# Third attention of an eight-core kernel: where the landmark scores and the slab's Q stand

## What was changed

Landmark scores and the slab's Q leave the front of the block. The scores are made behind the products of round 1, with their maxima on VectorE in round 1, their exponent on ScalarE in round 2, and their normalisation on VectorE in round 4. The slab's Q is made behind the products of the last round, into banks 0 and 1, and ScalarE copies it out there, ahead of its last copy of the products. The first chunk's maxima are turned (`rows_turn(0)`) ahead of units 8 and 9, in place of behind them.

```diff
--- before.py
+++ after.py
@@ -645,7 +645,6 @@
                         row_copy(0)
                         row_maximum(8)
                         row_maximum(9)
-                        landmarks_max()
                         for h in range(ROUNDS):
                             if h + 5 < ROUNDS:
                                 row_maximum(2 * h + 10)
@@ -656,6 +655,8 @@
                             if h % 4 == 0 and h >= 4:
                                 z_copy(h // 4 - 1)
                             if h == 1:
+                                landmarks_max()
+                            if h == 4:
                                 landmarks_norm()
                             if h == 2:
                                 nc.vector.tensor_reduce(pick[:, :, :], ident.rearrange("p (g a c) -> p a c g", g=4, a=2), AX.X, ALU.add)\
@@ -677,17 +678,17 @@
                             after(act, z_tr, c)
                             nc.scalar.copy(zall[:, c, :, :], z_bank(c)[:, 2 * P:4 * P].rearrange("p (n d) -> p n d", d=32)).then_inc(z_s, 1)
 
-                        for k, c in enumerate(Q_PARTS):
-                            after(act, a_q, k)
-                            nc.scalar.activation(qTa[:, c], bank[7 if k == 0 else 2][:, 0:c.stop - c.start], ACT.Identity, scale=qscale,
-                                                 bias=ab[:, 0:1]).then_inc(a_qT, 1)
                         for h in range(ROUNDS):
                             exponent(h)
-                            if h == 0:
+                            if h == 2:
                                 act.wait_ge(c_x, 3)
                                 nc.scalar.activation(e2[:, :, :], e2[:, :, :], ACT.Exp).then_inc(c_x, 1)
                             if h % 4 == 2 and h >= 6:
                                 z_store((h - 6) // 4)
+                        for k, c in enumerate(Q_PARTS):
+                            after(act, a_q, k)
+                            nc.scalar.activation(qTa[:, c], bank[k][:, 0:c.stop - c.start], ACT.Identity, scale=qscale,
+                                                 bias=ab[:, 0:1]).then_inc(a_qT, 1)
                         z_store(CHUNKS - 1)
 
                     @block.tensor
@@ -734,8 +735,6 @@
                         def rows_turn(c):
                             after(pe, r_max, 8 * c + 7)
                             after(pe, z_s, c - 2)
-                            if c == 0:
-                                pe.wait_ge(a_qT, 1)
                             if c == 1:
                                 pe.wait_ge(c_x, 3)
                             for s in range(2):
@@ -751,12 +750,12 @@
                             last.then_inc(z_tr, 1)
 
                         def slab_queries():
+                            after(pe, r_max, 8 * CHUNKS - 1)
                             for k, c in enumerate(Q_PARTS):
-                                nc.tensor.matmul(bank[7 if k == 0 else 2][:, 0:c.stop - c.start], aw[:, 0:D], xq[:, c], start=True, stop=True)\
+                                nc.tensor.matmul(bank[k][:, 0:c.stop - c.start], aw[:, 0:D], xq[:, c], start=True, stop=True)\
                                     .then_inc(a_q, 1)
 
                         def landmark_scores():
-                            pe.wait_ge(a_qT, 2)
                             for n in range(PAIRS):
                                 q_hi, q_lo = (q[:, 2 * n:2 * n + 2, :].rearrange("p h m -> p (h m)") for q in (qlb_hi, qlb_lo))
                                 o = bank[2][:, n * NM:(n + 1) * NM]
@@ -765,17 +764,18 @@
                                 last = nc.tensor.matmul(o, q_lo, kl_hi[:, :], start=False, stop=True)
                             last.then_inc(c_s, 1)
 
-                        for first, end in ((0, 4), (4, 8), (8, 10)):
+                        for first, end in ((0, 4), (4, 8)):
                             for n in range(3):
                                 for k in range(first, end):
                                     last = by_rows(k, n)
                                     if n == 2:
                                         last.then_inc(r_s, 1)
-                            if first == 0:
-                                slab_queries()
-                            if first == 4:
-                                landmark_scores()
                         rows_turn(0)
+                        for n in range(3):
+                            for k in (8, 9):
+                                last = by_rows(k, n)
+                                if n == 2:
+                                    last.then_inc(r_s, 1)
                         for h in range(ROUNDS):
                             for n in range(7):
                                 for i in range(2):
@@ -790,9 +790,12 @@
                                 rows_turn(h // 4 + 1)
                             if h:
                                 products(h - 1)
+                            if h == 1:
+                                landmark_scores()
                             if h % 4 == 1 and h >= 5:
                                 z_turn((h - 5) // 4)
                         products(ROUNDS - 1)
+                        slab_queries()
                         z_turn(CHUNKS - 1)
 
             with ExitStack() as inner:
```

## What the kernel has to compute

```python
x = L0_attn_hidden_states                      # (2, 2048, 128)
xn = _layernorm(x, axis=-1)
x = x + attn(xn) + ffn(xn)

def attn(hidden_states):
    qkv = hidden_states @ Wqkv + bqkv
    q, k, v = heads of qkv                     # (2, 16, 2048, 8)
    q = q * scale
    q_l = q.reshape(b, h, m, l, dh).mean(axis=3)          # 64 landmarks
    k_l = k.reshape(b, h, m, l, dh).mean(axis=3)
    attn1 = softmax(einsum('bhid,bhjd->bhij', q, k_l))    # every token's q: "the slab's Q"
    attn2 = softmax(einsum('bhid,bhjd->bhij', q_l, k_l))  # "the landmark scores"
    attn3 = softmax(einsum('bhid,bhjd->bhij', q_l, k))    # "third attention"
    attn2_inv = _moore_penrose_pinv(attn2, 6)
    out = attn1 @ (attn2_inv @ (attn3 @ v))
    return out @ Wout + bout
```

## Where the time went without the edit

| | |
|---|---|
| median of 3 runs | 703.04 us |
| profiled execution, its own time | 702.7 us |
| span of the slowest core (core 3) | 700.9 us |
| spans of the 8 cores | 695.5 to 700.9 us |
| granted TensorE clock, mean of a core | 0.971 (core 3) to 0.983 |
| busy: TensorE, VectorE, ScalarE, GpSimd | 92%, 83%, 77%, 66% |

### Its profile

The page is one execution under the profiler, slowest core; times in us unless marked ns, Lnnn a source line. Parts: engine busy times, 40 slices in busy tenths (PEclk is TensorE's granted clock), DMA queues, the critical chain, the costliest instruction groups (busy, mean ns, idle before and its releaser), DMA issues.

```text
span 700.9 us, 27010 instructions; the slowest of 8 cores (695.5 to 700.9 us)
## 1 busy us (share of the span) xinstructions
PE 646.6 (92%) x10297; PEld 523.7 (75%) x10297; DVE 584.1 (83%) x1486; ACT 539.2 (77%) x1170; POOL 465.5 (66%) x467
## 2 busy tenths in 40 slices
PE   2799888779999999999999999999999999999897
PEld 1467787457777788888888888888788877888686
DVE  4767274699999999999999999998999989999984
ACT  2624533577888999889998899988998888888765
POOL 2430270788876788887888788887888866666331
PEclk9958998699999999999999999999999999999999
DMA  7520002142343322443224322253322422222200
GB/s 189 88 68 3 17 20 62 39 111 67 84 125 83 92 79 62 113 132 78 79 63 134 111 77 78 62 151 94 82 73 64 122 63 62 62 63 62 62 6 16
DMA packets 42352, 54.22 MB, mean 77 GB/s; under 512 B 13044, under 2 KB 19954, under 8 KB 42226
## 3 DMA queue, kind: packets, MB, share of 16 engines
q1 hardware_dynamic: 42226, 52.50, 28.2%
HBM read 19.64 MB, written 0.33 MB: 28 GB/s over the span
## 4 chain that ended last, share of the span: by engine, by line
PE 67%; ACT 5%; issue 5%; DVE 5%; POOL 1%; DVEq 0%; ACTq 0%; POOLq 0%
PE psum L1664 9%; PE psum L1651 8%; PE psum L1573 7%; PE psum L1533 7%; PE psum L1542 6%; PE psum L1535 6%; PE psum L1534 6%; PE psum L1611 3%; PE psum L1549 3%; PE psum L1634 3%; PE psum L1623 2%; PE psum L1567 2%; DVE ss L1400 2%; PE psum L1704 1%; PE psum L1628 1%
## 5 line engine op out<-in xcount | busy, mean ns | idle before, releaser
L1330 DVE TENSOR_TENSOR rc<-psum,tab 128x512 f32<-128x512 f32 x124 | 85.7, 691 | 20.7 <-ACT sq L1183 9.5
L1112 POOL TENSOR_TENSOR rc<-rc,rs 128x512 f32<-128x512 f32 x62 | 79.2, 1277 | 34.7 <-DVE rs L1330 34.7
L1078 POOL TENSOR_TENSOR qkn<-rc,r 128x512 f32<-128x512 f32 x62 | 64.7, 1043 | 54.2 <-DVE r L1454 54.2
L1533 PE MATMUL psum<-wqkv_hi,xs_hi 128*128 128x512 f32 x186 | 85.8, 462 | 7.3 <-DVE rs L1330 5.9
L1330 DVE TENSOR_TENSOR rs<-psum,tab 128x512 f32<-128x512 f32 x124 | 84.4, 681 | 0.0
L1084 POOL TENSOR_TENSOR rc<-rc,rs 128x512 f32<-128x512 f32 x62 | 79.5, 1283 | 0.3 <-DVE rs L1330 0.3
L1126 POOL TENSOR_TENSOR e<-e,rden 128x512 f32<-128x512 f32 x62 | 64.7, 1043 | 21.8 <-DVE rden L1421 21.8
L1400 DVE TENSOR_REDUCE ss<-sq 128x16 f32<-128x1024 f32 x62 | 75.0, 1209 | 0.1
L1535 PE MATMUL psum<-wqkv_hi,xs_lo 128*128 128x512 f32 x186 | 74.9, 403 | 0.0
L1534 PE MATMUL psum<-wqkv_lo,xs_hi 128*128 128x512 f32 x186 | 74.5, 400 | 0.0
L1220 ACT COPY pT<-psum 64x512 f32<-64x512 f32 x124 | 72.0, 581 | 0.7
(11 more groups left out here) (221 smaller groups left out, 1698.8 us busy)
## 6 DMA issues: line engine op xcount, KB each, us to landing
v<-vtok SPq DMA_DIRECT2D x186, 128.0 KB, 2.4
stage<-in_L_ffn_Wqkv SPq DMA_DIRECT2D x36, 256.0 KB, 3.8
v<-vtok SPq DMA_DIRECT2D x124, 64.0 KB, 2.0
wo_sb<-in_L_ffn_Wo SPq DMA_DIRECT2D x6, 512.0 KB, 5.9
w_sb<-in_L_ffn_W SPq DMA_DIRECT2D x6, 341.0 KB, 4.5
xtok<-in_hidden SPq DMA_DIRECT2D x1, 768.0 KB, 9.3
consts<-in_constants SPq DMA_DIRECT2D x1, 768.0 KB, 14.1
w_sb<-in_L_ffn_W SPq DMA_DIRECT2D x6, 128.0 KB
```

Source lines behind the costliest of these rows:

```text
L1112: nc.gpsimd.tensor_tensor(whole, whole, rs[:, u.half, 0, :, :, :].rearrange("p h f d -> p (h f d)"), ALU.add)\
L1330: last = nc.vector.tensor_tensor(out, by_head, tab[:, u.layer % 2, i, u.t:u.t + 1, :].rearrange("p t (f d) -> p t f d", f=2) .broadcast_to ...
L1533: nc.tensor.matmul(out_bank, xs_hi[:, u.slot, :], wqkv_hi[:, lb, c], start=True, stop=False)
```

## On the chip

The edit cost 0.64% of the run time.

The changed kernel takes 707.32 us (median of 8 runs) against 703.81 us for the kernel before (8 runs). The ratio is 1.0064 with a 95% interval of 1.0038 to 1.0090, so it is slower by 4.5 us, with 2.7 to 6.3 us as the interval. The profiled execution took 707.28 us; its spans are 701.5 to 705.5 us.

A forecast was written before the change was run, and what follows sets the result against it. TensorE was taken to bound the block in order from the first round on, between two barriers. Terms -2.4 + 4.0 + 0.8 gave +2.4 us, shaded to +1.6: 704.6 us predicted, range 701.0 to 708.0.

The forecast's parts named there:

- the likeliest case: The whole kernel within 0.5% of the kernel before, chance 0.75; faster by over 0.5% had 0.07, slower 0.18.
- main term: Scores behind round 1's products, with nothing to hide them: 2.6 us at full clock, up to 5.2 at 0.50; 4.0 taken.
- the shading of the sum: Whole block: the summed +2.4 us was lowered to +1.6, as the clock might return sooner.
- The gain in front: Ahead of the rounds: second maxima wait only for the first, round 0 starts 2.0 us sooner; 2.4 us gained in all.
- another 0.4 us: Round 1 starts some 0.4 us earlier still, without the landmark maximum between the row maxima.
- a further 2 us: Round 1: thin scores may hold the clock at 0.50 longer, costing another 2 us; not in the sum.
- The end: Behind the last products: Q of 640 columns and its two copies come before TensorE's last turn and ScalarE's copy; 0.8 us added.

## Looking back

### Why the prediction was wrong

The prediction forecast 1.6 us more, and no difference beyond 0.5% as the likeliest case. Measured was a ratio of 1.0064, 4.5 us more. The time of 707.32 us lies within its range of 701.0 to 708.0. Its main term was of the right kind, scores that nothing hides any more, but too small: 4.0 us for what took 5.3. The step that missed by most was the shading of the sum, 0.8 us off because the clock might return sooner; it returned 6.3 us later. The gain in front was 1.0 us too large.

**The main cause.** The 24 landmark score products (64 columns each, every one with a weight load of 128 columns) hold TensorE for 5.3 us in round 1, at a granted clock of 0.50, and nothing else runs beside them; before, they took 2.9 to 3.1 us in front, nearly all at a clock of 1.00, while VectorE was taking maxima. With the scores alone put back in front the kernel took 704.73 us, a ratio to the kernel before of 1.0010 in place of 1.0064; the mean span (the time from first to last instruction, over the 8 cores) lay 2.2 us over that of the kernel before in place of 5.2. With the same 1536 columns left in round 1 but made by 3 products (of other data) in place of 24 it took 702.88 us, a ratio of 1.0006: 1.7 us of TensorE in place of 5.3, and a block shorter by 4.3 us. With the slab's Q alone put back in front it stayed at 708.25 us, a ratio of 1.0072. So the loss comes of the scores' place, not of Q's.

**The front, forecast as a gain of 2.4 us.** Right in kind, too large. Round 0 was to start 2.0 us sooner and round 1 another 0.4 us. Round 0 started 8.5 us into the block in place of 10.2, the mean of 8 cores: 1.7 us. The forecast was read off core 3, where it had started at 10.6; its start was forecast at 8.7 and came at 8.2. The further 0.4 us did not come. The two units that were moved behind the turn of the first maxima (`rows_turn(0)`) have their maxima later, the next unit waits for them (until 43.97, core 4), and from round 0 to the first `by_keys` of round 1 it took 2.4 us (42.99 to 45.41, core 4) in place of 2.05 (45.09 to 47.14, core 3). The first products came 14.1 us into the block in place of 15.5: 1.4 us.

**The scores in round 1, forecast as 4.0 us.** This term was mis-sized: every one of the 8 cores ran them at a clock of 0.50 and took 5.3 us. The row of the trace at 46 to 48 us showed 0.50, and the prediction wrote down 5.2 us for that level; it then took the middle between that and 2.6, which was low in itself, as the 24 had taken 2.9 us at full clock. The clock has two levels and was at the lower one from before 46 to past 56 us (core 3, kernel before), with the scores expected at 49:

```profile
46.00:56.00 10.00, 10.00 (x110) 7.33 (x107) 7.33 (x15) 3.59 (x4) 0.00 (x0) 0.50 0.01 2
56.00:58.00 2.00, 2.00 (x38) 1.46 (x37) 1.63 (x3) 1.02 (x1) 0.00 (x0) 0.81 0.00 0
```

The Trainium skill (TensorE: Matmul & The Clock Gate, "LDWEIGHTS (loading the stationary operand)") gives a weight load as its columns divided by 1.2 in ns, whatever the rows, which for 128 columns is 107 ns. The trace of before agrees at full clock, with 0.11 us from one score product to the next; at half clock it was 0.21. At that same half clock the 3 products of 512 columns that stood there in their place came 0.43 us apart (48.66 to 49.09), so the 64 columns alone would be some 0.05 us (an estimate): it is not they that set the pace. That the loads do was not tried apart from the number of products.

**The clock, for which the sum was shaded down by 0.8 us.** Wrong in sign. Full clock came back 25.2 us into the block in place of 18.9. Of these 6.3 us the front is -1.4 and the scores are 5.3; the other 2.4 us are rounds run at half clock, worth about half of that, 1.2 us (an estimate). The prediction had named this as a further 2 us and left it out of the sum. With three thick products in place of the scores full clock came 18.7 us into the block.

**The end, forecast as 0.8 us.** Right. From the end of the last products to the end of ScalarE's last copy it was 1.4 us before (81.56 to 82.95, core 3) and 2.3 us after (85.06 to 87.35, core 4): 0.9 us. Q's products put TensorE's last turn 1.10 us behind the last products (86.16) in place of 0.55 (82.11); Q's two copies on ScalarE put the last copy 0.82 us behind that turn (86.98) in place of 0.47 (82.58).

**The sum as measured.** -1.4 + 5.3 + 1.2 + 0.9 = +6.0 us, and the block grew by 6.1 us. The prediction held that all of this reaches the end. The mean span of the cores grew by 5.2 us over all executions, so most of it does.

**What was first thought and fell.** That the gap which Q leaves in front costs the clock, and that this is the loss, was refuted. With Q alone back in front the clock did rise 3.6 to 6.2 us into the block on all cores, for some 3 us, but TensorE had little to do in that stretch, 1.51 of 4 us on the slowest core, and the kernel stayed slow. That the scores only had to be moved behind the return of the clock was wrong too: in round 12 they took 2.9 to 3.3 us, but 4 of 8 cores fell back to a clock of 0.50 for 10 to 14 us, and the kernel took 707.97 us, a ratio of 1.0067.

### What to carry to other kernels

Ask of work that moves along an in-order engine what it ran beside, and what it will run beside. The scores were nearly free under the maxima of the first chunk, and cost their full time in rounds that TensorE bounds. Price it at the clock level that the stretch's row shows, not at a mean of the two levels. And count products as well as columns: 24 products of 64 columns, each with a full weight load, cost three times as much TensorE time as 3 of 512 with the same columns in all (5.3 against 1.7 us, both at a clock of 0.50), and full clock came back 2.9 us later than their own time explains. Last, the time of the slowest core hides small effects: the mean span of all cores over all executions followed the block in every kernel here to within 1 us.

### What was not expected of the hardware

The clock fell without a wait of TensorE. In the run with the scores in round 12 the granted clock of 4 of 8 cores went from 1.00 to 0.50 within 1.4 us of their end, before or behind it, and on all four TensorE shows as busy in the whole of the 8 us ahead of the scores and of the 8 us from their start, on the slowest 2.00 of 2.00 us in the stretches around the fall; with 3 products of 512 columns in the same place it stayed at 1.00 on all 8. The Trainium skill (TensorE: Matmul & The Clock Gate, "HAM oscillation — how this bites in real kernels") describes the fall behind waits of TensorE between bursts; here the trace shows one without such a wait. Why four cores fell and four did not is open: all had full clock and a busy TensorE when the scores began, and the scores took 2.9 us on the four that kept it and on two of those that fell (3.0 and 3.3 us on the two whose clock fell before their end). Nor was it tried whether the number of products or the length of their stretch (2.9 against 1.0 us) brings the fall.

In the front of the block full clock came back only where Q's products follow the first units without a gap: 3.3 to 6.2 us into the block (before and with Q back; for 3 to 3.5 us on 15 of the 16 cores, for 7 on one), and on no core where Q had been taken out, with or without 24 thin products in its front.
